# A two-layer decoder: experts chosen and slots numbered in the attention stream, expert rows gathered by a slot table and scattered to token order

## The chip, the cores and the metric

The kernel runs on one core of a Trainium2 chip. Five engines work side by side: PE (TensorE, matrix products), DVE (VectorE), ACT (ScalarE), POOL (GpSimd) and SP (SyncE, which issues most transfers). The metric is the device time of one execution in microseconds (us), as the median of several runs.

## The reference

A decoder of two layers with layer norms behind each part, on 2048 tokens of width 256, with a context of 1601 tokens, in float32. Only the last part is touched in what it computes with; cut to that and to the frame around it:

```python
x = _layernorm(x + _L0_attn_ref(x, ...))        # banded attention and a gelu FFN
x = _layernorm(x + _L0_xattn_ref(x, ctx, ...))
x = _layernorm(x + _L0_ffn_ref(x, ...))         # experts of low rank
x = _layernorm(x + _L1_attn_ref(x, ...))        # self-attention, 16 heads
x = _layernorm(x + _L1_xattn_ref(ctx, ctx, x, mask, ...))
x = _layernorm(x + _L1_ffn_ref(x, ...))

def _L1_ffn_ref(x, gate_w, gate_b, w1, b1, w2, b2):      # D 256, DFF 1024, 8 experts, top 2
    scores = x_flat @ gate_w + gate_b
    topk_vals, topk_idx = jax.lax.top_k(scores, TOP_K)
    topk_probs = jax.nn.softmax(topk_vals, axis=-1)
    combine_w = jnp.zeros((T, N_EXPERTS), x.dtype).at[tok, topk_idx].add(topk_probs)
    h = jax.nn.relu(jnp.einsum('td,edf->etf', x_flat, w1) + b1[:, None, :])
    y = jnp.einsum('etf,efd->etd', h, w2) + b2[:, None, :]
    return jnp.einsum('te,etd->td', combine_w, y)
```

## The kernel before, in words

x is kept twice in SBUF: `x_tok` (16 tiles of 128 tokens, token on the partition) and `x_fm` (feature on the partition). Both attentions of the second layer are one stream, `decoder_attention` with the name d1. A plan written in Python lays all its work out by "pairs" (one key tile of one step); a step is one group of heads for one chunk of 512 queries. When the last step of a chunk is through, `Plan.close_chunks` places the closing work of that chunk over the next pairs: turning, the output product, the residual, the norm of four tiles (`scale`) and the turned copies into x_fm (`fm`). Every engine walks the same list of pairs, so the plan sets each engine's order. The stream has 8 chunks, four of self-attention (segment 0) and four of cross-attention (segment 1).

Behind the stream stand three blocks, with a barrier in front of each: `route` (logits of all 2048 tokens, the two best experts of each, `gates`), `place_tokens` (numbers the 4096 choices so that those of one expert are consecutive and start at a multiple of 128, writes this slot number of every choice to `slots`, and scatters the rows of x into the DRAM tensor `x_slots`, 32 indirect transfers of 128 rows on POOL), and `expert_ffn`. The experts' weights, 16 transfers of 1 MB, are issued by SP: three experts' in `route`, the rest in `place_tokens`. `x_slots` was zeroed much earlier, beside the first layer.

`expert_ffn` works on 39 tiles of 128 slots, each of one expert, which is read from a table at run time (`value_load`, L2504). For tile i: SP loads 128 consecutive rows (`x_rows`, one buffer); PE turns them (`turn_x`), ACT copies them (`copy_x`); PE does the product with w1 (`up`, L2548); DVE copies it to SBUF; PE turns it (`turn_h`); ACT applies bias and relu; PE does the product with w2 (`down`, L2567); DVE adds the bias (L2652, `y_rows`, one buffer); SP stores 128 consecutive rows to `y_slots`. The loop is software-pipelined. PE's and SP's order is

```python
with pe.Fori(0, N - 2) as i:          # PE
    up(i + 1)
    e = expert_of(pe, i)
    turn_x(i + 2)
    down(i, e)
    turn_h(i + 1)
with sp.Fori(0, N - 2) as i:          # SP
    sp.wait_ge(s_xturn, i + 2)
    load(i + 2)
    store(i)                          # waits for the bias add of tile i
```

`up` waits for `s_resident`, which POOL raises for each expert whose weights have landed. Behind the tiles POOL gathers for each tile of tokens the two rows of y by `slots` (32 indirect transfers, `y_two`, four buffers), DVE adds both with their weights (L2663, L2667), makes the statistics (L300, L302) and normalizes (L317), and SP stores the output.

## Time and profile before

| | before |
|---|---|
| time, median of 3 runs (lowest, highest) | 3046.66 us (3045.34, 3050.92) |
| time of the profiled execution, its span | 3047.43 us, 3045.7 us |
| mean granted TensorE clock | 0.948 |
| busy PE / DVE / ACT / POOL | 2741.8 us (90%) / 2004.5 (66%) / 1614.2 (53%) / 302.6 (10%) |
| 2600 to 2674 us (routing, placing) | PE busy 12.00 of 74 us, 300 GB/s of transfers |
| 2674 to 2996 us (39 expert tiles) | PE busy 316.34 of 322 us |
| 2996 to 3046 us (tail) | PE 0, DVE 30.91, POOL 31.07 of 50 us |

Busy times are sums over the span; an engine with a high share need not be what the end waits for in a given stage. A clock of 1.00 is TensorE's full 2.4 GHz, 0.50 its lower level of 1.2 GHz.

### The profile page before, as it was taken

How to read it: one execution, taken by the hardware profiler on the slowest of the kernel's cores; microseconds unless marked ns; L12 is line 12 of the kernel's file. 1: busy time of each engine (PE TensorE's matmuls, PEld its weight loads, DVE VectorE, ACT ScalarE, POOL GpSimd, SP SyncE). 2: the span in 40 equal slices, each digit the busy share in tenths (PEclk: the TensorE clock that was granted, in tenths of full speed). 3: DMA queues.
4: the chain of work that ended last, by engine and by line, in shares of the span. 5: the costliest groups of instructions: out<-in, count | busy, mean ns of one | idle time of the engine just before them, and what ended most of it. 6: DMA issues, size and time to landing. Idle time of an engine off the chain costs nothing. (4 is left out here: it accounts for less than half of the span.)

```text
span 3045.7 us, 85811 instructions
## 1 busy us (share of the span) xinstructions
PE 2741.8 (90%) x35674; PEld 1361.9 (45%) x35675; DVE 2004.5 (66%) x4025; ACT 1614.2 (53%) x3062; POOL 302.6 (10%) x446
## 2 busy tenths in 40 slices
PE   6798978999988988999999999999999998289992
PEld 3575643444545553233333333333343433057672
DVE  4443148888844236889899998999999994222224
ACT  2224223666663222477777777877777778023331
POOL 2117011000110002111000000000000000300004
PEclk9898988999998999799999999999999999699996
DMA  5523032011010004221221221111111110710103
GB/s 160 130 45 110 1 98 82 16 27 40 3 38 13 0 1 136 82 67 39 64 53 29 64 54 38 47 46 57 46 46 46 46 46 2 283 36 31 34 31 91
DMA packets 115181, 173.65 MB, mean 57 GB/s; under 512 B 20139, under 2 KB 90684, under 8 KB 114452
## 3 DMA queue, kind: packets, MB, share of 16 engines
q1 hardware_dynamic: 109012, 160.12, 18.3%
q0 software_dynamic: 5824, 8.49, 0.9%
q8 instruction: 271, 4.44, 0.6%
q14 instruction: 74, 0.60, 0.1%
HBM read 127.63 MB, written 40.51 MB: 55 GB/s over the span
## 5 line engine op out<-in xcount | busy, mean ns | idle before, releaser
L1402 DVE TENSOR_REDUCE d_part_max<-d_ps_m 128x1 f32<-128x512 f32 (+1 forms) x1964 | 1107.6, 622 | 61.1 <-PE d_ps_m L1389 40.3
L1720 ACT ACTIVATE d_prob<-d_ps_s 128x512 f32<-128x512 f32 x1856 | 958.7, 604 | 229.9 <-PE d_ps_s L1579 228.1
L1389 PE MATMUL d_ps_m<-k_st,q_st 97*32 97x512 bf16 (+1 forms) x5296 | 465.9, 356 | 0.4 <-DVE d_part_max L1402 0.4
L1579 PE MATMUL d_ps_s<-q_st,k_st 98*32 98x512 bf16 x5104 | 442.7, 382 | 13.0 <-ACT d_prob L1720 10.7
L784 DVE TENSOR_REDUCE x_part_max<-x_att_ps_m 128x1 f32<-128x512 f32 (+2 forms) x578 | 305.4, 581 | 45.4 <-PE x_att_ps_m L760 19.7
L1025 ACT ACTIVATE x_att_prob<-x_att_ps_s 128x1024 f32<-128x1024 f32 (+3 forms) x296 | 258.2, 921 | 129.9 <-PE x_att_ps_s L906 77.7
L1595 PE MATMUL d_ps_o<-d_prob,a_values 128*32 128x512 f32 x2048 | 264.1, 591 | 0.0
L1579 PEld LDWEIGHTS d_ps_s<-q_st,k_st 98*32 98x32 bf16 x5104 | 136.5, 96 | 265.3 <-ACT d_prob L1720 165.6
L1389 PE MATMUL d_ps_m<-q_st 97*32 97x512 bf16 (+1 forms) x2560 | 225.2, 357 | 0.0
L1389 PEld LDWEIGHTS d_ps_m<-k_st,q_st 97*32 97x32 bf16 x5296 | 140.8, 96 | 173.9 <-issue 70.3
L1595 PE MATMUL d_ps_o<-d_prob,x_values 128*32 128x512 f32 x1664 | 214.7, 592 | 0.2 <-ACT d_prob L1720 0.2
L1579 PE MATMUL d_ps_s<-q_st 98*32 98x512 bf16 x2320 | 202.1, 381 | 4.3 <-ACT d_prob L1720 3.9
L906 PE MATMUL x_att_ps_s<-q_st,k_st 98*32 98x512 bf16 (+3 forms) x2368 | 193.1, 358 | 13.1 <-DMA q_st<-x_neg_row 6.3
L760 PE MATMUL x_att_ps_m<-k_st,q_st 97*32 97x512 bf16 (+4 forms) x2312 | 201.8, 342 | 2.7 <-DVE x_part_max L784 1.5
L2601 ACT ACTIVATE l1f_h_cols<-l1f_ps_t,l_b 128x128 f32<-128x128 f32 x312 | 84.7, 382 | 136.8 <-PE l1f_ps_t L2559 136.8
L2567 PE MATMUL l1f_ps_y<-l_w,l1f_h_cols 128*128 x624 | 143.4, 383 | 2.2 <-ACT l1f_h_cols L2601 2.2
L2548 PE MATMUL l1f_ps_h<-l_w,l1f_x_cols 128*128 x312 | 142.3, 599 | 1.3 <-ACT l1f_x_cols L2592 0.7
L939 PE MATMUL x_att_ps_o<-x_att_prob,v_grp 128*32 128x512 f32 (+3 forms) x1184 | 139.2, 541 | 0.4 <-ACT x_att_prob L1025 0.4
L2646 DVE COPY l1f_h_rows<-l1f_ps_h 128x512 f32<-128x512 f32 x78 | 53.9, 692 | 126.1 <-PE l1f_ps_h L2548 126.1
L2567 PEld LDWEIGHTS l1f_ps_y<-l_w,l1f_h_cols 128*128 128x128 f32 x624 | 116.7, 192 | 17.8 <-issue 2.9
L1579 PEld LDWEIGHTS d_ps_s<-q_st 98*32 98x32 bf16 x2320 | 62.0, 96 | 115.1 <-ACT d_prob L1720 68.5
L1389 PEld LDWEIGHTS d_ps_m<-q_st 97*32 97x32 bf16 x2560 | 67.9, 96 | 83.7 <-issue 33.4
(337 smaller groups left out, 3304.4 us busy)
## 6 DMA issues: line engine op xcount, KB each, us to landing
k_st<-parts_k SPq DMA_DIRECT2D x90, 256.0 KB, 5.3
k_st<-parts_k SPq DMA_DIRECT2D x90, 208.0 KB, 4.6
l_w<-in_l_w SPq DMA_DIRECT2D x16, 1024.0 KB, 14.5
q_st<-parts_q SPq DMA_DIRECT2D x48, 256.0 KB, 4.6
q_st<-parts_q SPq DMA_DIRECT2D x192, 64.0 KB
q_st<-parts_k SPq DMA_DIRECT2D x30, 256.0 KB
q_st<-parts_k SPq DMA_DIRECT2D x30, 208.0 KB
parts_q<-a_proj_parts SPq DMA_DIRECT2D x16, 384.0 KB, 2.5
```

Source lines behind the costliest of these rows:

```text
L760: mm = pe.matmul(out[q:q + COLUMNS, :], q_st[0:rows, slot, j, start:start + COLUMNS], k_st[0:rows, slot, j, k:k + w], start=(half == 0), s ...
L784: dve.tensor_reduce(self.part[:, h * QT + a, i:i + 1], bank[:, 0:w], AX.X, ALU.max).then_inc(s_read, 1)
L906: mm = pe.matmul(bank[q:q + COLUMNS, hh, q0:QC], k_st[0:ROW_MAX + 1, bass.ds(slot(g), 1), h, key:key + COLUMNS], q_st[0:ROW_MAX + 1, bass. ...
L939: mm = pe.matmul(ps_o[32 * j:32 * j + 32, q0:QC], v_grp[:, kt, j, :], prob[:, k % 2, j, q0:QC], start=(i == 0), stop=(i == n - 1), skip_gr ...
L1025: act.activation(prob[:, k % 2, 2 * u:2 * u + 2, q0:QC], bank[:, :, q0:QC], ACT.Exp, scale=scale).then_inc(s_prob, 1)
L1389: mm = pe.matmul(bank[q:q + COLUMNS, 0:w], self.query(s, h, ROW_MASK + 1, a * P + q, COLUMNS), self.key(s, h, ROW_MASK + 1, k, w), start=T ...
L1402: dve.tensor_reduce(self.part[:, h * QT + a, i:i + 1], bank[:, 0:w], AX.X, ALU.max).then_inc(s_read, 1)
L1579: mm = pe.matmul(ps_s[n % len(ps_s)][k:k + COLUMNS, :], maxima.key(s, h, ROW_MAX + 1, kt * P + k, COLUMNS), maxima.query(s, h, ROW_MAX + 1 ...
L1595: mm = pe.matmul(ps_o[32 * j:32 * j + 32, :], value_block(segments[si].values, kt, g * GH + j), prob[:, p % 2, j, :], start=(i == 0), stop ...
L1720: act.activation(prob[:, p % 2, h, :], ps_s[n % len(ps_s)][:, :], ACT.Exp, scale=scale).then_inc(s_prob, 1)
L2548: mm = pe.matmul(ps_h[hh][:, :], x_cols[:, m, :], w1_sb[:, bass.ds(e, 1), m, hh * QC:(hh + 1) * QC], start=(m == 0), stop=(m == DT - 1))
L2567: mm = pe.matmul(ps_y[:, 0:D], h_cols[:, f, :], w2_sb[:, bass.ds(e, 1), f, :], start=(f == 0), stop=(f == FT - 1))
```

## The change

The routing moves into the stream. For each chunk of segment 1 the plan places, behind its closing work: a store of the finished x_tok tiles to a DRAM tensor `x_rows` in token order (SP), the logits (PE, DVE), the choice of two experts (11 DVE operations), the ranks (16 small bf16 products on PE that count earlier choices of the same expert), the slot numbers (5 DVE operations), and 8 indirect transfers on POOL that write two ids of every choice (its row of x, its row of y, in 64 bytes) into a table `slot_rows` at its slot. For the last chunk the 8 transfers stand at the start of the expert block. Every expert has a fixed region of 16 tiles in the table, so numbering needs no totals; the tables of tiles (expert, region) are made in the expert block. The blocks `route` and `place_tokens` are gone, and the zeroed 5 MB of x_slots give way to 1.2 MB of zeros in the id table.

In the expert block SP issues all weights, raises `s_resident` itself behind these issues, and later loads the y rows of the tail with plain transfers; POOL gathers the x rows of each tile by ids and scatters the y rows to token order by ids; ACT reads the tile's place in the table and issues the transfers of the ids. PE's order in the loop is the same. In the tail ACT multiplies the second row by its weight and does the last normalization, POOL adds, and DVE does the rest. The stream's own projection weights give up their buffer for a shared one.

The diff, cut to its core:

```diff
 # Plan.close_chunks
+            if si == 1:
+                after = start + (11 if k == len(self.chunks) - 1 else 13)
+                for a in range(QT):
+                    self.tasks[start + 11 + a].append(("keep_x", c, a))
+                    self.tasks[after + a].append(("logit", c, a))
+                for stage in range(Routing.CHOICE):
+                    self.tasks[after + QT + stage].append(("choose", c, stage))
+                self.tasks[after + QT + Routing.CHOICE + 1].append(("rank", c))
+                for stage in range(Routing.SLOTS):
+                    self.tasks[after + QT + Routing.CHOICE + 1 + stage].append(("slot", c, stage))
+                if k < len(self.chunks) - 1:
+                    self.tasks[after + QT + Routing.CHOICE + 1 + Routing.SLOTS].append(("place", c))
...
+class Routing:
+    def logits(self, pe, t, bank):
+        for m in range(DT):
+            mm = pe.matmul(bank[:, 0:E], self.x_fm[:, m, t * P:(t + 1) * P], self.gate.w[:, m, :],
+                           start=(m == 0), stop=(m == DT - 1))
+        mm.then_inc(self.s_product, 1)
+    def ranks(self, pe, c, bank):
+        pe.wait_ge(self.s_gates, 2 * (c + 1))
+        pe.matmul(bank[:, 0:width], self.cst["before"][:, :], flat, start=True, stop=False, skip_group_check=True)
+        for j in range(1, 2 * QT):
+            pe.matmul(bank[:, j * E:width], self.cst["ones"][:, :], flat[:, 0:width - j * E], start=False,
+                      stop=(j == 2 * QT - 1), skip_group_check=True)
+        for j in range(2 * QT):
+            mm = pe.matmul(bank[:, width:width + E], self.cst["ones"][:, :], flat[:, j * E:(j + 1) * E],
+                           start=(j == 0), stop=(j == 2 * QT - 1), skip_group_check=True)
+        mm.then_inc(self.s_count, 1)
+    def place(self, pool, c, s_cleared):
+        pool.wait_ge(self.s_slots, c + 1)
+        for n in range(c * 2 * QT, (c + 1) * 2 * QT):
+            pool.indirect_dma_start(self.inverse, bass.IndirectOffsetOnAxis(self.slots[:, n:n + 1], 0),
+                                    self.ids[:, n, :], None).then_inc(self.s_placed, 16)
+    def keep_x(self, sp, t):
+        sp.dma_start(self.x_rows[1 + t * P:1 + (t + 1) * P, :], self.x_tok[:, t, :]).then_inc(self.s_kept, 16)
...
 # expert_ffn, SP
-            sp.wait_ge(s_scatter, 16 * 2 * NT)
-            load(0)
-            sp.wait_ge(s_xturn, 1)
-            load(1)
-            with sp.Fori(0, N - 2) as i:
-                sp.wait_ge(s_xturn, i + 2)
-                load(i + 2)
-                store(i)
-            store(N - 2)
-            store(N - 1)
+            load_expert_biases(sp, t["l1_b1"], t["l1_b2"], b1_sb, b2_sb, s_biases)
+            load_experts(sp, t["l1_w1"], t["l1_w2"], w1_sb, w2_sb, s_expert)
+            for e in range(E):
+                sp.wait_ge(s_expert[e], 32)
+                sp.sem_inc(s_resident, 1)
+            sp.wait_ge(s_stored, 16 * N)
+            for n in range(NT):
+                if n >= DEPTH:
+                    sp.wait_ge(s_sum, n - DEPTH + 1)
+                sp.dma_start(y_two[:, n % DEPTH, :, :], y_dram[1 + 2 * n * P:1 + 2 * (n + 1) * P, :]
+                             .rearrange("(p s) n -> p s n", s=2)).then_inc(s_two[n % DEPTH], 16)
...
 # expert_ffn, ACT
+            def gather_ids(i, first=False):
+                if not first:
+                    act.wait_ge(s_row, 16 * i)
+                act.dma_start(x_ids[:, :], ids_of(i)).then_inc(s_x_ids, 16)
+            def scatter_ids(i, first=False):
+                if not first:
+                    act.wait_ge(s_stored, 16 * i)
+                act.dma_start(y_ids[:, :], ids_of(i)).then_inc(s_y_ids, 16)
-            with act.Fori(0, N - 2) as i:
+            with act.Fori(1, N - 3) as i:
                 copy_x(i + 2)
+                gather_ids(i + 3)
+                scatter_ids(i)
                 relu(i + 1)
...
+            for n in range(NT):
+                share(n)
+                if n % 4 == 3 and n > 4:
+                    norm.root(act, n // 4 - 1)
+                if n >= 8:
+                    normed(n - 8)
...
 # expert_ffn, POOL
-            for e in range(E):
-                pool.wait_ge(s_expert[e], 32)
-                pool.sem_inc(s_resident, 1)
...
+            routing.place(pool, NQ - 1, None)
+            pool.wait_ge(routing.s_kept, 16 * NT)
+            def gather(i, first=False):
+                pool.wait_ge(s_x_ids, 16 * (i + 1))
+                if not first:
+                    pool.wait_ge(s_xturn, i)
+                pool.indirect_dma_start(x_rows[:, :], None, routing.x_rows,
+                                        bass.IndirectOffsetOnAxis(x_ids[:, 0:1], 0)).then_inc(s_row, 16)
+            def scatter(i):
+                pool.wait_ge(s_y_ids, 16 * (i + 1))
+                pool.wait_ge(s_y, i + 2)
+                pool.indirect_dma_start(y_dram, bass.IndirectOffsetOnAxis(y_ids[:, 1:2], 0), y_rows[:, :],
+                                        None).then_inc(s_stored, 16)
+            gather(0, first=True)
+            gather(1)
+            for i in range(N - 2):
+                gather(i + 2)
+                scatter(i)
+            scatter(N - 2)
+            scatter(N - 1)
+            for n in range(NT):
+                pool.wait_ge(s_share, n + 1)
+                pool.tensor_tensor(x_tok[:, n, :], x_tok[:, n, :], y_two[:, n % DEPTH, 1, :],
+                                   ALU.add).then_inc(s_second, 1)
...
 # expert_ffn, DVE, for each tile of tokens in the tail
-                dve.scalar_tensor_tensor(out=x_tok[:, t, :], in0=y_two[:, t % DEPTH, 0, :],
-                                         scalar=part[:, 0, t:t + 1], in1=x_tok[:, t, :], op0=ALU.mult,
-                                         op1=ALU.add).then_inc(s_first, 1)
-                dve.scalar_tensor_tensor(out=x_tok[:, t, :], in0=y_two[:, t % DEPTH, 1, :],
-                                         scalar=part[:, 1, t:t + 1], in1=x_tok[:, t, :], op0=ALU.mult,
-                                         op1=ALU.add).then_inc(s_sum, 1)
+                dve.wait_ge(s_second, n + 1)
+                dve.scalar_tensor_tensor(out=x_tok[:, n, :], in0=y_two[:, n % DEPTH, 0, :], scalar=part[:, 0, n:n + 1],
+                                         in1=x_tok[:, n, :], op0=ALU.mult, op1=ALU.add).then_inc(s_sum, 1)
```

What stands on POOL from the end of the stream on, before. `x_slots` is the tensor of scattered rows, `l1f_y_two` the two gathered rows of y; the branches are the ends of blocks:

```order
L2100 MEMSET l1r_order 128x1 x8
L2030 UNCONDITIONAL_BRANCH
L2427 UNCONDITIONAL_BRANCH
L2432 DMA x_slots<-x_tok,l_slots 4992x256 x32
L2337 UNCONDITIONAL_BRANCH
L2615 UNCONDITIONAL_BRANCH
L2627 DMA l1f_y_two<-y_slots,l_slots 128x256 x32
L2464 UNCONDITIONAL_BRANCH
```

POOL has no transfer while the tiles run. The same place of POOL after the change, with the first round of tiles; `slot_rows` is the table of ids, `y_rows` the DRAM tensor of y in token order:

```order
L2749 UNCONDITIONAL_BRANCH
L1479 DMA slot_rows<-l_ids,l_slots 19328x16 x8
L2759 DMA l1f_x_rows<-x_rows,l1f_x_ids 128x256 x3
L2765 DMA y_rows<-l1f_y_rows,l1f_y_ids 4097x256
L2759 DMA l1f_x_rows<-x_rows,l1f_x_ids 128x256
```

From here scatter (L2765) and gather (L2759) alternate: the gather for tile i+3 stands behind the scatter of tile i, and both on one engine.

SP in the expert block before, with the loop written once (the rows between L2519 UNCONDITIONAL_BRANCH and COMPARE_AND_BRANCH; ISA and REGISTER_ALU work out addresses and counts):

```order
L2509 DMA l1f_x_rows<-x_slots 128x256 x2
L2519 UNCONDITIONAL_BRANCH
L2519 ISA
L2509 ISA
L2509 DMA l1f_x_rows<-x_slots 128x256
L2512 REGISTER_ALU
L2513 ISA
L2513 DMA y_slots<-l1f_y_rows 128x256
L2519 REGISTER_ALU
L2519 COMPARE_AND_BRANCH
L2513 DMA y_slots<-l1f_y_rows 128x256 x2
L2527 DMA out<-x_tok 128x256 x16
```

The loads and stores of the tiles are SP's here, and the weights (L2442, L2443) stand in the two blocks ahead. After the change SP has the weights in this block and nothing of the loop; the eight pairs of L2513 and L2514 are the weights of the eight experts, of which one pair stands here:

```order
L2591 UNCONDITIONAL_BRANCH
L2519 DMA l_b<-in_l_b 128x64
L2520 DMA l_b<-in_l_b 128x2048
L2513 DMA l_w<-in_l_w 128x2x1024
L2514 DMA l_w<-in_l_w 128x8x256
...
L2602 DMA x_fm<-y_rows 128x512 x16
L2606 DMA out<-x_tok 128x256 x16
```

The increments of `s_resident` stand between the last weight and the first y load (L2602).

## Rows read from the trace of the kernel before

A timeline row has the start and the length in us, the engine (SPq is SP's transfer issue, PEld PE's weight load), the line, the operation and output<-inputs by name; in brackets the idle time before it and what ended it. A windows row has from:to and length, then busy time and count of PE, PEld, DVE, ACT and POOL, the granted PE clock, the busy share of the DMA engines and GB/s. A chain row has start, length and what. "DMA to landing" is from the start of the issue.

**Rows 1.** Windows: the stretch of the expert tiles

```profile
2674.00:2996.00 322.00, 316.34 (x1326) 218.61 (x1324) 70.51 (x117) 100.90 (x352) 0.00 (x0) 0.99 0.10 31
```

**Rows 2.** Timeline of one period of the tiles

```profile
2690.06 0.42 DVE L2652 TENSOR_TENSOR l1f_y_rows<-l1f_ps_y,l_b 128x256 f32<-128x256 f32 x1 [3.09 <-PE l1f_ps_y L2567]
...
2690.66 0.37 SPq L2513 DMA_DIRECT2D y_slots<-l1f_y_rows  x1
2691.58 0.35 SPq L2509 DMA_DIRECT2D l1f_x_rows<-x_slots  x1
...
2693.64 0.14 PEld L2537 LDWEIGHTS l1f_ps_x<-ident,l1f_x_rows 128*128 128x128 f32 x1 [0.36 <-issue]
2693.95 0.38 PE L2537 MATMUL l1f_ps_x<-ident,l1f_x_rows 128*128 128x128 f32 x2
...
2694.47 0.38 ACT L2592 ACTIVATE l1f_x_cols<-l1f_ps_x 128x256 f32<-128x256 f32 x1 [1.91 <-PE l1f_ps_x L2537]
...
2698.04 0.42 DVE L2652 TENSOR_TENSOR l1f_y_rows<-l1f_ps_y,l_b 128x256 f32<-128x256 f32 x1 [3.09 <-PE l1f_ps_y L2567]
```

**Rows 3.** The tile l1f_x_rows: its loads, from issue to landing

```profile
DMA to landing us min/median/max: 1.9/2.0/2.2
```

**Rows 4.** Timeline where the stream ends and the routing blocks begin

```profile
2597.60 1.66 ACT L1738 ACTIVATE x_fm<-d_ps_m 128x256 f32<-128x256 f32 x4 [4.95 <-PE d_ps_m L1640]
...
2600.36 0.36 SPq L2448 DMA_DIRECT2D l_b<-in_l_b  x1
```

**Rows 5.** Timeline of SP at its last weight issue

```profile
2641.04 1.11 SPq L2443 DMA_DIRECT2D l_w<-in_l_w  x1
```

**Rows 6.** Chain of waits at the first expert tile

```profile
2674.97 5.42 PE l1f_ps_h L2548 x8
```

**Rows 7.** Timeline where the scatters of rows begin on POOL

```profile
2627.66 0.18 DVE L2417 CAST l_slots<-l1p_slot_f 128x32 uint32<-128x32 f32 x1
...
2628.14 1.16 POOL L2432 DMA_INDIRECT x_slots<-x_tok,l_slots  x1 [27.48 <-DVE l_slots L2417]
...
2629.60 0.98 POOL L2432 DMA_INDIRECT x_slots<-x_tok,l_slots  x1 [0.30 <-issue]
```

**Rows 8.** Timeline of the end of the tiles and the tail

```profile
2994.10 0.42 DVE L2652 TENSOR_TENSOR l1f_y_rows<-l1f_ps_y,l_b 128x256 f32<-128x256 f32 x1 [7.94 <-PE l1f_ps_y L2567]
...
3000.75 0.48 DVE L2663 SCALAR_TENSOR_TENSOR x_tok<-l1f_y_two,l1f_part,x_tok 128x256 f32<-128x256 f32 x1 [6.23 <-DMA l1f_y_two<-y_slots,l_slots]
...
3001.79 0.43 DVE L300 BATCH_NORM_STATS2 l1f_rn_stat<-x_tok 128x6 f32<-128x256 f32 x1
3002.25 0.18 DVE L302 BATCH_NORM_AGGREGATE l1f_rn_mean_var<-l1f_rn_stat 128x2 f32<-128x6 f32 x1
```

**Rows 9.** Windows: a plain step of the stream, and one closing a chunk

```profile
2411.57:2446.33 34.76, 34.65 (x581) 13.96 (x577) 33.07 (x69) 27.34 (x53) 0.00 (x0) 1.00 0.18 51
2446.33:2487.74 41.41, 41.30 (x653) 16.38 (x645) 38.16 (x84) 29.53 (x60) 1.26 (x2) 1.00 0.15 43
```

**Rows 10.** The tile l1f_y_two: POOL's 32 gathers, from issue to landing

```profile
DMA to landing us min/median/max: 2.7/2.8/3.4
```

**Rows 11.** Line L2504: ACT's reads of the table of tiles (min/median/max ns)

```profile
L2504 ACTq TENSOR_LOAD <-l_tile_expert x39: 274/279/477, 2680.7 to 2979.9; - x39
```

**Rows 12.** Timeline of DVE in the choosing of experts, first and eleventh operation

```profile
2609.87 0.22 DVE L2119 TENSOR_REDUCE l1r_best<-l1r_logit 128x8 f32<-128x64 f32 x1
...
2612.44 0.23 DVE L2125 TENSOR_TENSOR l_gates<-l1r_same,l1r_first 128x64 f32<-128x64 f32 x1
```

**Rows 13.** POOL's groups by line and shape: its adds in the stream

```profile
L1785 POOL TENSOR_TENSOR x_tok<-x_tok,d_bo 128x256 f32<-128x256 f32 x32 | 25.8, 821 | 1.2
```

**Rows 14.** Timeline of PE at the last tile

```profile
2988.54 5.40 PE L2567 MATMUL l1f_ps_y<-l_w,l1f_h_cols 128*128 x16 [2.18 <-ACT l1f_h_cols L2601]
```

**Rows 15.** Windows of two stretches with little work on PE

```profile
2584.00:2594.00 10.00, 6.49 (x76) 2.89 (x76) 3.93 (x12) 2.06 (x5) 0.00 (x0) 1.00 0.01 2
2989.50:2991.50 2.00, 2.00 (x6) 1.63 (x5) 0.00 (x0) 0.09 (x1) 0.00 (x0) 0.50 0.00 0
```

More of the change, by code:

```diff
@@ L1228, in __init__ @@
         self.place_entries()
-        self.tasks = [[] for _ in range(self.total + 32)]
+        self.tasks = [[] for _ in range(self.total + TAIL)]
         self.unit_list, self.v_tiles = [], 0
@@ L1312, in set_ring @@
         self.banks, self.order = banks, []
-        for p in range(self.total + 32):
+        for p in range(self.total + TAIL):
             if p < self.total:
@@ L1316, in set_ring @@
             self.order += [("out", s) for s in range(len(self.steps)) if self.out_at[s] == p]
-            self.order += [task for task in self.tasks[p] if task[0] in ("turn", "prod", "fm", "unit", "v")]
+            self.order += [task for task in self.tasks[p] if task[0] in ("turn", "prod", "fm", "unit", "v", "logit", "rank")]
         self.index = {step: r for r, step in enumerate(self.order)}
@@ L1529, in _ @@
                 sp.dma_start(bo_sb[:, si, :], t[f"{seg.name}_bo"].to_broadcast((P, D))).then_inc(s_wo, 16)
-            for p in range(plan.total + 32):
+            for p in range(plan.total + TAIL):
                 for s in range(1, len(plan.steps)):
@@ L1672, in v_product @@
                 mm.then_inc(s_vmm, 1)
-            for p in range(plan.total + 32):
+            for p in range(plan.total + TAIL):
                 if p < plan.total:
@@ L1703, in _ @@
                         v_product(task)
+                    elif task[0] == "logit":
+                        n = task[1] * QT + task[2]
+                        pe.wait_ge(s_xfm, NT + n + 1)
+                        bank_free(task)
+                        routing.logits(pe, n, plan.bank(task))
+                    elif task[0] == "rank":
+                        bank_free(task)
+                        routing.ranks(pe, task[1], plan.bank(task))
         @block.scalar
@@ L1756, in split @@
                                bias=bias).then_inc(s_high, 1)
-            for p in range(plan.total + 32):
+            for p in range(plan.total + TAIL):
                 if p < plan.total:
@@ L1802, in _ @@
             pool.memset(segments[1].values[:, :], 1.0).then_inc(s_ones, 1)
-            for p in range(plan.total + 32):
+            routing.make_tables(pool)
+            for p in range(plan.total + TAIL):
                 for task in plan.tasks[p]:
@@ L1893, in add_value_bias @@
                                   vb_sb[:, :].rearrange("p (h d) -> p h d", d=SH), ALU.add).then_inc(s_vout, 1)
-            for p in range(plan.total + 32):
+            for p in range(plan.total + TAIL):
                 if p < plan.total:
@@ L2493, in expert_ffn @@
         s_resident = sem("resident")
-        s_part, s_first, s_sum, s_out = map(sem, ("part", "first", "sum", "out"))
+        s_table, s_tables, s_x_ids, s_y_ids, s_delta, s_top = map(sem, ("table", "tables", "x_ids", "y_ids", "delta", "top"))
+        s_part, s_second, s_sum, s_shift, s_share, s_out = map(sem, ("part", "second", "sum", "shift", "share", "out"))
         s_two = [sem(f"two{i}") for i in range(DEPTH)]
@@ new lines, in _ @@
+            link(dve.tensor_reduce(tiles[:, :], over[:, :, :], AX.X, ALU.add))
+            link(dve.tensor_copy(end[:, 0:1], tiles[:, 0:1]))
+            for e in range(1, E):
+                link(dve.tensor_tensor(end[:, e:e + 1], end[:, e - 1:e], tiles[:, e:e + 1], ALU.add))
+            link(dve.tensor_scalar(tiles[:, :], tiles[:, :], -1.0, float(NT), ALU.mult, ALU.add))
+            link(dve.tensor_scalar(ladder[:, :], grid[0:1, :, :].rearrange("p e n -> p (e n)")[:, 0:EXPERT_TILES],
+                                   1.0 / P, None, ALU.mult))
```

400 lines of the change are left out of this document (235 added, 165 removed).

## The prediction

> **What bounds the kernel now.** I read the busy shares first: PE 90%, DVE 66%, ACT 53%, POOL 10%. That is an average over stages, so the stages that the change touches were read one by one, by windows and by the timeline.
>
> The expert tiles: over 322 us PE is busy for 316 at a granted clock of 0.99 [rows 1]. One tile is as long as from one bias add to the next, 2698.04 − 2690.06 = 7.98 us [rows 2], so the loop is PE's own work. But the rows of x come late already. The bias add of tile i ends at 2690.48, SP issues the store of y at 2690.66 and, behind it, the load of x rows for tile i+3 at 2691.58; the load takes 2.0 us [rows 3], lands at 2693.6, and PE turns these rows at 2693.95 [rows 2]. The reader is to see that at most 0.3 us is spare there, and PE's weight load for the turn, from 2693.64, already needs a part of it. Any lengthening of "bias add, store, load" is paid on PE in every tile.
>
> The stretch ahead of the tiles: the last x_fm copy of the stream ends at 2597.60 + 1.66 = 2599.26, SP's first issue of the routing blocks is at 2600.36, a barrier of 1.1 us [rows 4]; SP's last weight issue ends at 2642.15 [rows 5], and the first up product starts at 2674.97 [rows 6]. PE waits nearly all of that for the numbering, the zeroed table and the scatters, which start at 2628.14 [rows 7].
>
> The tail: from the last bias add's end (2994.52) to the span's end at 3045.7 are 51.2 us, set by POOL's 32 gathers, one after another (DVE waits 6.23 us for the first two) [rows 8].
>
> The stream: PE has 34.65 of 34.76 us busy in a step and 41.30 of 41.41 in one where a chunk is closed [rows 9]: PE-bound, with DVE at 92 to 95%.
>
> **The loop of tiles, the term that decides.** After the change POOL issues scatter(i) and then gather(i+3) from one queue, and waits for bias add i in front of both. POOL starts 0.30 after the DVE instruction that it waits for (2627.84 to 2628.14), a first indirect DMA after a wait takes 1.16 and one behind another 0.98, with 0.30 between them [rows 7]. A gather of 128 rows lands 2.8 after its start (2.7 to 3.4) [rows 10]. So from the bias add's end to the rows' landing: 0.30 + 1.07 (the middle of 0.98 and 1.16) + 0.30 + 2.8 = 4.47; the weight load of the turn, 0.14 [rows 2], is then uncovered, with a little for waking PE 0.18: 4.65 us. Before, PE turned 3.47 us after the bias add (2693.95 − 2690.48). From the turn to the next bias add's end, PE's down product and DVE's add stand unchanged: 2698.46 − 2693.95 = 4.51. The new period is 4.65 + 4.51 = 9.16 us, 1.18 more, in the 36 tiles whose gather stands behind a scatter (3 to 38): **+42 us**. What is late next: turn_x, hence down, hence the next bias add, so the delay doesn't shrink. Bounds: everything at its shortest (0.98, 2.7) gives 0.99 a tile, +36; at its longest (1.16, 3.4) 1.87, +67. I take the middle of the issue and the median of the landing.
>
> The row that speaks for this price is the gather's 2.8 us against the plain load's 2.0 [rows 3, 10]. The Trainium skill ("DMA: Bandwidth & Descriptors", Latency and other measured facts) gives a first byte of about 1 us on GpSimd's path and 0.6 on Sync's and ScalarE's, 0.4 apart, where these rows have 0.8; by it, as an estimate, a tile would lose 0.78, the loop +28, and the sum would end at −10 instead of +4.
>
> The ids of a tile: ACT does, between copy_x and relu, two table reads of 0.28 [rows 11] and two DMA issues. The copy ends 0.90 after the turn (2694.85) [rows 2]; with issues at SP's pitch of 0.92 [rows 2] the y ids start 2.1 to 2.4 after the turn and, at 2.0 to land [rows 3], are there at 4.1 to 4.4. POOL wants them 4.51 + 0.30 = 4.81 after it. They are hidden with 0.4 to 0.7 us to spare; if that cover is gone, each us is paid once a tile. ACT's relu stands behind these issues, but what it reads is turned by PE only behind down, later than both issues. The x ids come a round earlier.
>
> **Ahead of the tiles.** The last chunk's routing stays behind the stream's last copy: logits about 1.2; 11 choosing operations, each 0.255 after the last (2609.87 to 2612.44 is eleven of them, here on half as wide a tile) [rows 12], 2.8; the rank products with their waits about 2.2 by the stream's product price below; five slot operations 1.3. That is 7.5: 2606.8, and with the same barrier of 1.1 the expert block starts at 2607.9. There SP issues all 18 weight and bias DMAs, and only behind them come its waits that raise s_resident. Today the same 18 issues take from 2600.36 to 2642.15, 41.8 us [rows 4, 5]; without the scatters beside them I take 39 (38 to 42). The first up product waits for that: 2607.9 + 39 + 0.1 = 2647.0, against 2674.97: **−28 us** (−25 to −29). POOL's eight placements (8 × 1.27), the landing (3.4), the ids (2.3) and the first gather (3.1) end at about 2627 and hide under the weights. If the gate of SP were not there, they would be the path.
>
> **The tail.** Bias add's end 2994.52, scatter 0.30 later, landing 2.8 to 3.4, a plain load of y (2.0 for half the size, I take 2.3), ACT's share (0.38, as the copy in [rows 2]), POOL's add 0.82 [rows 13] and small gaps: DVE starts at about 3001.5. Then 16 tiles of one multiply-add 0.48, statistics 0.43 and aggregate 0.18 [rows 8] with gaps, 1.2 each, since one multiply-add less than before is in them: 19.2, and three scale groups of 0.4: 3021.9. Root, reciprocal, shift (some 0.3 each) and four normalizations on ACT (0.42 each, from the copy in [rows 2]) take about 3, the last store 2.0: end at 3026.9, **−19 us** (−15 to −20). POOL's add of 0.82 and ACT's two operations a tile fit under DVE's 1.2.
>
> **The stream.** Closing a chunk adds 72 matmuls and 6.65 us to a step (41.41 − 34.76) [rows 9], 0.092 each. A chunk's routing adds 24 small matmuls, 2.2 us on PE, and 21 DVE operations of about 0.22 [rows 12], 4.6. PE would be at 43.5, DVE at 42.8: PE still bounds, but two nearly full engines that wait for each other lose something, so I take 3 between 2.2 and 4.6, for three chunks: **+9** (0 if the step has slack that a window doesn't show; +14 if DVE's time is paid; +21 if each chunk also waits once). SP's stores of x, POOL's placements and the smaller zero fill lie beside idle queues; uncovered, the placements would cost 10 a chunk, but nothing in the stream waits for them.
>
> **Sum** against the profiled execution, whose time of 3047.43 is 0.8 over the median of the runs: 42 − 28 − 19 + 9 = +4, 3051.5, or about **3051** as a median. The loop's loss and the two gains nearly cancel: with 38 us gained elsewhere, the break-even is a delay of 38/36 = 1.06 us a tile, close under my 1.18. A difference of 0.2% (6.1 us) is about what a measurement of this kernel tells from none, so 3040.6 to 3052.8 counts as the same.
>
> **Rivals.**
> (a) The gather is in time: if a gather stood ahead of its scatter in effect, or landed in 2.0, the period stays near 7.98, and the time is 3047 − 28 − 19 + 9 = 3009. For it: PE's slack in the turn isn't zero. Against: the order on POOL is fixed, and 2.8 is the median of 32 gathers [rows 10]. 0.13. A landing half-way between the two rows, at 2.4 us, would make the delay 0.78 and the time 3037; no gather of [rows 10] took less than 2.7, so 0.04. That is the case of the Trainium skill's two first-byte figures.
> (b) The other side, slower beyond doubt: the y ids come late. Scatter then starts late, and gather with it. It decides from an issue pitch on ACT of about 1.2 us instead of 0.92; with 0.5 to 1.0 us more a tile the time is 3070 to 3087. For it: four register steps and two reads stand in front of these issues. Against: the 0.4 to 0.7 us. 0.13.
> (c) PE's clock falls in the new idle time of each tile. At 2988.54, after a wait of 2.18 us, the down product took 5.40 instead of 3.6, and the granted clock stood at 0.50, its lower level of 1.2 GHz [rows 14, 15]; 1.8 × 36 gives +64, about 3116. Against: in 2584 to 2594 PE was busy for only 6.49 of 10 us at a granted clock of 1.00 [rows 15], and here it would be busy for some 87%. 0.05. The Trainium skill ("TensorE: Matmul & The Clock Gate", A second HAM failure mode) tells of a kernel whose short idle times between groups of products made the clock swing; the rows above show both outcomes in this kernel.
> (d) The start isn't held by SP's issues: the first up product stands at about 2629, 18 us sooner, 3033. Against: the waits are behind the issues in SP's program. 0.06.
> (e) The stream hides all of its new work (3042, 0.05) or pays DVE's time in full and a wait in each chunk (3063, 0.06).
>
> **Chances.** The forecast, with its own range 3040 to 3067, has 0.48: of it 0.02 counts as faster, 0.22 (up to 3053) as the same, 0.24 as slower. (a) with its half-way case gives 0.17 to faster; (b) and (c) 0.18 to slower; (d) 0.05 to faster and 0.01 to the same; (e) 0.02 to faster, 0.03 to the same, 0.06 to slower. Together: faster 0.26, same 0.26, slower 0.48. The range takes in (a) and (b), 3006 to 3088, and leaves out the clock.
>
> **What the changed profile would show.** Right: period of tiles 9.0 to 9.3, PE's idle time in front of the turn of x with the gather as releaser, clock near 1.00; first up product at about 2656 (the stream's +9 included) behind SP's increments; the tail about 32 us from the last bias add; steps with routing some 3 us longer. Wrong: period under 8.5, or idle time in front of down; scatter waiting for y ids; a stretch of the loop at the lower clock; first up product long ahead of SP's last weight issue. The sum hangs above all on one landing time that is multiplied by 36: 0.2 us in it are 7 us of the total.

## The result and the profile after

The change makes the kernel slower: 3083.86 us median (3083.07 to 3088.99, four runs) against 3046.0 of the kernel before in the same job, a ratio of 1.0125 (95% interval 1.0112 to 1.0138). The profiled execution took 3083.19 us with a span of 3081.4, 35.7 us more than before.

The span falls into five stretches that both traces mark: up to the norm of the first closed chunk, from there to the norm of the last, to the first up product, to the start of the last bias add, to the end.

| stretch | before | after | difference | predicted |
|---|---|---|---|---|
| start to first closed chunk (POOL's d_inv) | 1477.81 | 1480.06 | +2.3 | 0 |
| first to last closed chunk | 1117.53 | 1129.22 | +11.7 | +9 |
| last closed chunk to first up product | 79.63 | 52.94 | -26.7 | -28 |
| first up product to last bias add | 319.13 | 385.12 | +66.0 | +42 |
| last bias add to the end | 51.6 | 34.1 | -17.5 | -19 |
| sum | 3045.7 | 3081.4 | +35.7 | +4 |

The two gains came nearly as forecast. The loop of tiles takes 24 of the 32 us that the forecast missed. Windows of the kernel after, the whole loop and its middle (columns as in [rows 1]):

```profile
2662.20:3047.80 385.60, 329.33 (x1324) 216.74 (x1324) 70.54 (x117) 99.60 (x350) 73.01 (x75) 0.99 0.13 35
2700.00:2980.00 280.00, 239.32 (x975) 157.90 (x975) 52.03 (x86) 72.22 (x254) 55.48 (x57) 1.00 0.10 27
```

PE is busy for 85% of the loop, where [rows 1] had 98%, and its granted clock stays at 0.99 to 1.00: the work is the same, and PE waits. What it waits for is in the chain of waits; one period of it in the kernel after (start, length, what):

```profile
2873.74 0.44 DVE l1f_y_rows L2835
2874.17 0.02 issue
2874.20 0.02 POOLq L2764
2874.21 0.52 issue
2874.73 0.02 POOLq L2758
2874.75 0.19 issue
2874.94 0.98 POOL y_rows L2765
2875.93 0.30 issue
2876.23 2.78 DMA l1f_x_rows<-x_rows,l1f_x_ids
2879.01 0.12 issue
2879.13 0.43 PE l1f_ps_x L2616 x2
2879.57 3.62 PE l1f_ps_y L2646 x16
```

Before, this stretch was a chain of PE's products alone. Now each period is bias add, scatter, gather, landing, turn, down, and again bias add: 9.68 us (2883.42 - 2873.74) instead of 7.98. The reader is to see two things that the forecast didn't have: 0.77 us between the bias add's end and POOL's start, with two pieces of the sequencer in it (L2764 is the wait for the bias add; L2758 is the next gather's wait for the turn of x, which the trace has ahead of the scatter), and both turns of x (0.43) in front of down, since PE now has nothing else to overlap them with. The granted clock of 1.00 is that of the profiled execution; in single periods of kernels 4 and 9 it fell (see kernel 9).

The first tile's start, timeline of the kernel after:

```profile
2637.82 13.01 ACTq L2703 DMA_DIRECT2D l1f_x_ids<-slot_rows  x2
2649.89 0.66 PE L2616 MATMUL l1f_ps_x<-ident,l1f_x_rows 128*128 128x128 f32 x2 [30.55 <-DMA l1f_x_rows<-x_rows,l1f_x_ids]
2662.22 6.07 PE L2627 MATMUL l1f_ps_h<-l_w,l1f_x_cols 128*128 x8 [11.67 <-SPq L2597]
```

The first up product waits for SP (L2597 is its increment of s_resident), 40.5 us behind the first issue of the block at 2621.71, as forecast (39). But the rows of the first tile come at 2649.9, not at 2627: ids and gather are slow beside the weights.

Two smaller costs. The norm of the routed chunks, POOL's timeline, in the kernel before and in the one after:

```profile
2179.17 1.04 POOL L1797 TENSOR_TENSOR d_inv<-d_variance,d_power 128x4 f32<-128x4 f32 x1
2325.75 1.04 POOL L1797 TENSOR_TENSOR d_inv<-d_variance,d_power 128x4 f32<-128x4 f32 x1
```

```profile
2181.33 1.04 POOL L1969 TENSOR_TENSOR d_inv<-d_variance,d_power 128x4 f32<-128x4 f32 x1
2331.84 1.04 POOL L1969 TENSOR_TENSOR d_inv<-d_variance,d_power 128x4 f32<-128x4 f32 x1
```

A chunk behind which one is routed takes 150.5 us instead of 146.6, so 3.9 for each of three chunks. And the zero fill, which the forecast took as free, SP's timeline after:

```profile
239.48 0.68 SPq L2932 DMA_DIRECT2D slot_rows<-zeros  x1
240.19 5.25 SPq L2934 DMA_DIRECT2D slot_rows<-zeros  x1
245.49 0.31 SPq L2936 DMA_DIRECT2D x_rows<-zeros  x1
```

The second fill, though small, holds SP for 5.25 us behind the large one, and the block that closes the first attention starts only then (PE's first product there at 246.34, before at 241.50). About 2 us of it are left at the first closed chunk.

### The profile page after: what moved, and what is told of

It reads as the page before. It is cut to its first block and busy times, and to the rows that moved or that the text cites. A ratio compares the mean times of both kernels' runs of the same rounds, so it can differ in the third digit from the quotient of the medians.

```text
span 3081.4 us, 86427 instructions
## 1 busy us (share of the span) xinstructions
PE 2756.1 (89%) x35766; PEld 1365.1 (44%) x35767; DVE 1994.9 (65%) x4029; ACT 1628.7 (53%) x3090; POOL 361.2 (12%) x513
## 5 line engine op out<-in xcount | busy, mean ns | idle before, releaser
L909 PE MATMUL x_att_ps_s<-q_st,k_st 98*32 98x512 bf16 (+3 forms) x2368 | 194.0, 360 | 11.7 <-DMA q_st<-x_neg_row 5.8
L2627 PE MATMUL l1f_ps_h<-l_w,l1f_x_cols 128*128 x312 | 142.9, 601 | 12.3 <-SPq L2597 11.7
L2835 DVE TENSOR_TENSOR l1f_y_rows<-l1f_ps_y,l_b 128x256 f32<-128x256 f32 x39 | 16.6, 425 | 190.9 <-PE l1f_ps_y L2646 190.9
```

The source lines that it names most:

```text
L909: mm = pe.matmul(bank[q:q + COLUMNS, hh, q0:QC], k_st[0:ROW_MAX + 1, bass.ds(slot(g), 1), h, key:key + COLUMNS], q_st[0:ROW_MAX + 1, bass. ...
L2627: mm = pe.matmul(ps_h[hh][:, :], x_cols[:, m, :], w1_sb[:, bass.ds(e, 1), m, hh * QC:(hh + 1) * QC], start=(m == 0), stop=(m == DT - 1))
```

## The experiments

All kernels start from the changed one. Times without an interval are single runs, of which the traces are read.

**1. The order of two waits.**

```diff
-                pool.wait_ge(s_y_ids, 16 * (i + 1))
                 pool.wait_ge(s_y, i + 2)
+                pool.wait_ge(s_y_ids, 16 * (i + 1))
```

> The changed kernel with the two waits of a scatter in the other order: first for the bias add, then for the ids. Theory (the chain from bias add to scatter to gather to turn sets the period, and 0.47 us of it is that the wait for the bias add stands in an instruction of its own ahead of the transfer, so that preparing the transfer begins only when it is over): POOL starts the scatter 0.30 after the bias add instead of 0.77, the period goes from 9.69 to 9.22 us, 36 x 0.47 = 17 us less, about 3067. Rival (0.77 is what a scatter needs after any wait): period 9.69, 3084.

Measured 3064.78 us, ratio to the kernel before 1.0061 (1.0044 to 1.0077), 19 less than the changed kernel; 27 of the 38 periods are 9.05 to 9.30 us. Timeline of this kernel, from two rounds:

```profile
2722.89 0.42 DVE L2835 TENSOR_TENSOR l1f_y_rows<-l1f_ps_y,l_b 128x256 f32<-128x256 f32 x1 [4.25 <-PE l1f_ps_y L2646]
...
2723.59 0.98 POOL L2765 DMA_INDIRECT y_rows<-l1f_y_rows,l1f_y_ids  x1 [6.90 <-DVE l1f_y_rows L2835]
...
2870.13 0.35 ACTq L2708 DMA_DIRECT2D l1f_y_ids<-slot_rows  x1
...
2871.77 0.42 DVE L2835 TENSOR_TENSOR l1f_y_rows<-l1f_ps_y,l_b 128x256 f32<-128x256 f32 x1 [4.35 <-PE l1f_ps_y L2646]
...
2872.63 0.98 POOL L2765 DMA_INDIRECT y_rows<-l1f_y_rows,l1f_y_ids  x1 [7.06 <-DVE l1f_y_rows L2835]
```

In 31 of the 39 rounds POOL now starts 0.28 after the bias add's end instead of 0.77, as in the first round shown (2723.59 against 2723.31). In the other eight it starts 0.34 to 0.44 after it, as in the second (2872.63 against 2872.19). This remainder has another owner: the chain of waits leads there from POOL to the y ids, which land at 2871.86, with the same 0.52 and 0.19 behind them (start, length, what):

```profile
2870.13 1.73 DMA l1f_y_ids<-slot_rows
...
2871.90 0.52 issue
...
2872.44 0.19 issue
2872.63 0.98 POOL y_rows L2765
```

The penalty has moved to the ids' wait. Where the ids land 0.49 us or more before the bias add's end it is hidden; where they land 0.33 to 0.43 before it, a part of it shows. The theory holds; the ids are right behind.

**2. Gather ahead of scatter.**

```diff
             gather(1)
-            for i in range(N - 2):
-                gather(i + 2)
+            gather(2)
+            for i in range(N - 3):
+                gather(i + 3)
                 scatter(i)
+            scatter(N - 3)
```

> The changed kernel with POOL's order in the loop turned round: the gather for tile i+3 ahead of the scatter of tile i instead of behind it. Theory (x rows are late because their gather stands behind a scatter that waits for the bias add): the gather goes out as soon as its ids are there, the period falls to 8.0 to 8.3 us with the x ids next in line, about 3084 - 36 x 1.5 = 3030 (3022 to 3034). Rival 1 (a gather beside scatters lands late whatever the order, or the ids are the limit): period above 8.8, over 3050. Rival 2 (scatter now comes late behind a waiting gather and holds the next bias add): the idle time moves in front of the bias add, period 8.6 to 9.2.

Measured 3015.41 us, ratio 0.9893 (0.9877 to 0.9910): 68 us less than the changed kernel, and faster than the kernel before. The period is 7.98 in all but the first and the last two tiles. The expected 3030 was 15 too high: it counted 1.5 us a tile, and 1.70 and the excess of the longer periods came back. Timeline of one round:

```profile
2868.31 0.38 PE L2616 MATMUL l1f_ps_x<-ident,l1f_x_rows 128*128 128x128 f32 x2
...
2869.67 0.35 ACTq L2703 DMA_DIRECT2D l1f_x_ids<-slot_rows  x1
...
2871.47 0.96 POOL L2759 DMA_INDIRECT l1f_x_rows<-x_rows,l1f_x_ids  x1 [4.87 <-DMA l1f_x_ids<-slot_rows]
...
2872.39 0.42 DVE L2837 TENSOR_TENSOR l1f_y_rows<-l1f_ps_y,l_b 128x256 f32<-128x256 f32 x1 [3.09 <-PE l1f_ps_y L2646]
...
2873.60 0.98 POOL L2765 DMA_INDIRECT y_rows<-l1f_y_rows,l1f_y_ids  x1 [1.17 <-DVE l1f_y_rows L2837]
...
2876.29 0.38 PE L2616 MATMUL l1f_ps_x<-ident,l1f_x_rows 128*128 128x128 f32 x2
```

The gather goes out as soon as its ids are there, 0.9 us before the bias add, and by its 2.8 its rows land at about 2874.3, 2 us before their turn. The scatter still starts 0.79 after the bias add's end, and nobody waits for it. So the loop's whole loss came from the place of the gather in POOL's queue; both rivals fall.

**3. The count of resident experts raised between the issues, and the large fill last.**

```diff
-            load_experts(sp, t["l1_w1"], t["l1_w2"], w1_sb, w2_sb, s_expert)
-            for e in range(E):
-                sp.wait_ge(s_expert[e], 32)
-                sp.sem_inc(s_resident, 1)
+            for e in range(E + 2):
+                if e < E:
+                    load_expert(sp, e, t["l1_w1"], t["l1_w2"], w1_sb, w2_sb, s_expert)
+                if e >= 2:
+                    sp.wait_ge(s_expert[e - 2], 32)
+                    sp.sem_inc(s_resident, 1)
```

> The changed kernel with SP raising the count of resident experts between its weight issues (behind the issues of expert e it waits for expert e-2), and with the large zero fill issued last of the three fills instead of first. Theory (first up product waits for SP's last issue): it comes 30 us behind the first weight issue instead of 40.5, when the first rows are turned and copied; the next tiles then wait for ids and gathers that share the transfer engines with the weights, so of 10 us some 3 to 8 are kept. Fill: the closing of the first attention starts 5 us earlier, and 2 us are left of that at the start of the stream. Together 3084 - 5 to - 10 = 3074 to 3079. Rival (first rows are as late as the weights, and the fill's 5 us have another cause): 3084.

Measured 3082.79 us, ratio 1.0121 (1.0104 to 1.0138). The small fills now take SP 0.44 and 0.35, and the first closed chunk stands at 1477.34 instead of 1480.06: that part holds. The first up product does come 30.4 us behind the block's first issue at 2618.74, but nothing is kept of it. Timeline of this kernel:

```profile
2649.16 6.17 PE L2629 MATMUL l1f_ps_h<-l_w,l1f_x_cols 128*128 x8 [1.01 <-ACT l1f_x_cols L2674]
...
2660.84 0.69 PE L2618 MATMUL l1f_ps_x<-ident,l1f_x_rows 128*128 128x128 f32 x2 [5.50 <-DMA l1f_x_rows<-x_rows,l1f_x_ids]
...
2670.57 0.44 PE L2618 MATMUL l1f_ps_x<-ident,l1f_x_rows 128*128 128x128 f32 x2 [3.26 <-DMA l1f_x_rows<-x_rows,l1f_x_ids]
```

PE now waits for the rows of tiles 1 and 2. SP's gate and the slow ids stand side by side, and taking away the gate alone gives next to nothing; for the start that is the rival's half. For the fill the other kernels say the same as this one: in the four profiled executions with the large fill first (changed kernel, 1, 2 and 4) the first closed chunk stands at 1479.1 to 1483.0, in the seven with it last at 1473.8 to 1477.4.

**4. More work on PE in one chunk, on DVE in the next.**

```diff
-        for m in range(DT):
+        for m in list(range(DT)) * (2 if t // QT == 0 else 1):
...
+        if c == 1 and stage == Routing.CHOICE - 1:
+            for n in range(2 * Routing.CHOICE - 1):
+                self.link(dve, dve.tensor_tensor(self.spare[:, :, :], self.same[:, :, :], self.same[:, :, :], ALU.mult))
```

> The changed kernel with the logits of the first routed chunk computed twice (8 more float32 products on PE) and 11 more operations like those of the choice on DVE in the second routed chunk; outputs are the same. Theory (a step of the stream with routing is as long as PE's work): the first chunk's interval grows by what the products take, 150.5 to about 151.8 us (8 x 0.16), the second by less than 0.5. Rival (DVE's work or its chain sets it): first chunk the same, second +2.5 (11 x 0.225).

One run, 3086.93 us. The interval behind the first routed chunk went from 150.51 to 152.29 (+1.78), that behind the second from 150.52 to 154.29 (+3.77). Windows of the logits' line alone in that first interval, in the changed kernel and in this one (busy time and count of PE and of PEld, then clock, share and rate):

```profile
2179.00:2328.00 149.00, 2.35 (x16) 2.09 (x16) 1.00 0.18 51
2181.00:2330.00 149.00, 4.14 (x32) 3.88 (x32) 1.00 0.18 51
```

Each float32 product is two instructions on PE, and the eight more take 1.79 us of PE, 0.22 each and not 0.16: the interval grows by just that. So PE's work is paid at its own time, as the theory says. The eleven operations take 2.4 us on DVE, one behind another at a pitch of 0.23, and cost 3.77, which the theory denied and the rival put at 2.5. Neither holds alone: work on either engine is paid, and DVE's, placed in one block, at over its own time.

**5 and 6. The weights in another rhythm** (with gathers first and the large fill last). SP issues two experts, raises their counts, waits for the rows of tile 1, and issues the rest one by one (5) or without waiting for each transfer (6):

```diff
+            for e in range(E):
+                load_half(sp, e, 0, t["l1_w1"], t["l1_w2"], w1_sb, w2_sb, s_expert)
+                if e > 1:
+                    sp.wait_ge(s_expert[e], 16)
+                load_half(sp, e, 1, t["l1_w1"], t["l1_w2"], w1_sb, w2_sb, s_expert)
...
+                if e == 1:
+                    sp.wait_ge(s_row, 32)
```

> Gathers ahead of scatters (as in e2_gather_first), the large zero fill last (as in e3_resident), and the weights in another rhythm: SP issues the biases and the first two experts, raises the count for each as it lands, waits until the rows of tile 1 are in, and then issues the other twelve transfers of 1 MB one at a time, each when the one before has landed. Theory (the first tiles are late because their ids and rows share the transfer engines with 16 MB of weights: 6 us to land instead of 2.7): first up product 20 us behind the block's start instead of 40, tiles at 8.0 to 8.5 us from then on; 3015 - 2 - 18 = 2995 (2990 to 3003). Rival (the ids' table is late for another reason, or the remaining weights slow as many tiles later): no better than 3010.

> As e5_paced, but from the rows of tile 1 on the other six experts' weights are issued without waiting for landings. Theory (contention on landing): the tiles in the 30 us after that stand at 10 to 14 us instead of 8, some 8 to 15 us more than e5_paced. Rival (ids and rows are only slow behind a long queue at the start): as e5_paced.

Measured 3013.24 us, ratio 0.9897 (0.9881 to 0.9914), for kernel 5, and 3011.97 in one run of kernel 6. The first up product comes some 23 us behind the block's first issue, near the expected 20, and the gain is given back in the tiles that follow. Timeline of kernel 5:

```profile
2641.22 6.05 PE L2637 MATMUL l1f_ps_h<-l_w,l1f_x_cols 128*128 x8 [0.97 <-ACT l1f_x_cols L2682]
...
2677.36 0.43 PE L2626 MATMUL l1f_ps_x<-ident,l1f_x_rows 128*128 128x128 f32 x2 [2.65 <-DMA l1f_x_rows<-x_rows,l1f_x_ids]
...
2687.91 0.44 PE L2626 MATMUL l1f_ps_x<-ident,l1f_x_rows 128*128 128x128 f32 x2 [2.17 <-DMA l1f_x_rows<-x_rows,l1f_x_ids]
```

In kernel 5 the first five periods are 8.9 and then 10.4 to 11.0 us, as long as weights flow, even one transfer at a time; in kernel 6 two are 10.5 and 14.6, and then all are 7.98. So the tiles are late beside the weights, as both theories say, but pacing doesn't cure it: my 2995 was wrong, the rival's "no better than 3010" came, and 6 is as fast as 5 where its theory had it 8 to 15 us slower.

**7. The routing tasks at every second pair** (on top of 5).

```diff
-                    self.tasks[after + QT + stage].append(("choose", c, stage))
+                    self.tasks[after + wide * (QT + stage)].append(("choose", c, stage))
```

> As e5_paced, with the routing tasks of the first three chunks at every second pair of the plan instead of at every pair. Theory (PE and DVE are nearly full over the whole stream, so work added is paid wherever it stands): a chunk's interval stays 3.9 us above that of the kernel before (150.5 against 146.6), the time as e5_paced. Rival (only the crowding behind the closing work is paid): 1 to 2 us above it, 6 to 9 us off the total.

Measured 3010.34 us, ratio 0.9890 (0.9874 to 0.9907). The three intervals fall by 0.15, 0.35 and 0.96 us, 1.5 of 11.7. The theory holds: what is added is paid almost wherever it stands. As a difference of whole times, 2.9 us, this isn't clear of the runs' spread.

**8. Ids loaded once, six tiles ahead** (on top of 6).

```diff
-            def gather_ids(i, first=False):
+            def load_ids(i):
+                if i >= RING:
+                    act.wait_ge(s_stored, 16 * (i - RING + 1))
+                act.dma_start(ids[:, i % RING, :], ids_of(i)).then_inc(s_ids[i % RING], 16)
...
             def scatter(i):
-                pool.wait_ge(s_y_ids, 16 * (i + 1))
                 pool.wait_ge(s_y, i + 2)
```

> As e6_unpaced, with the ids of a tile loaded once into a ring of eight buffers, six tiles ahead, and used by its gather and by its scatter; ACT issues one transfer of ids a tile instead of two, and a scatter waits for the bias add alone. Theory (beside the weights both ids and rows are late, one behind the other): the tiles of that stretch wait for the rows alone, which have nearly a period of 8 us to land, so 8 to 15 us of the loss come back: 3012 - 8 to - 15 = 2997 to 3004. Rival (rows beside the weights are late by themselves): 3008 to 3012.

Measured 3000.05 us, ratio 0.9846 (0.9829 to 0.9862), 12 less than kernel 6. Timeline:

```profile
2665.38 0.96 POOL L2756 DMA_INDIRECT l1f_x_rows<-x_rows,l1f_ids  x1 [3.42 <-PE l1f_ps_x L2628]
...
2673.39 0.96 POOL L2756 DMA_INDIRECT l1f_x_rows<-x_rows,l1f_ids  x1 [3.33 <-PE l1f_ps_x L2628]
```

POOL now waits for PE's turn, not for ids; the periods are 7.98 to 8.1 from the first tile on, though SP's last weight is issued at 2673.6 and lands at 2685, and a gather's landing reaches 6.7 there. The edit also writes ACT's loop out instead of looping it, which wasn't run by itself.

**9. The same with the gather behind the scatter again.**

> As e8_ring, but with the gather of tile i+3 behind the scatter of tile i, as in the changed kernel; no ids are on the way in the loop, and the scatter waits for the bias add alone. Theory (POOL starts 0.30 after the bias add when that is the only wait): period 0.30 + 0.98 + 0.30 + 2.78 + 0.12 + 4.72 = 9.20 us; 36 x (9.20 - 7.98) = 44 us over e8_ring, about 3045. Rival (0.77 belongs to a scatter after any wait): 9.67, 61 us over e8_ring.

One run, 3059.75 us, 60 over kernel 8. Taken as a total, that is the rival's number, but the trace says otherwise. Timeline:

```profile
2867.56 0.42 DVE L2831 TENSOR_TENSOR l1f_y_rows<-l1f_ps_y,l_b 128x256 f32<-128x256 f32 x1 [4.29 <-PE l1f_ps_y L2658]
2868.26 0.98 POOL L2761 DMA_INDIRECT y_rows<-l1f_y_rows,l1f_ids  x1 [6.93 <-DVE l1f_y_rows L2831]
2869.55 0.96 POOL L2756 DMA_INDIRECT l1f_x_rows<-x_rows,l1f_ids  x1 [0.30 <-issue]
```

With one wait, POOL starts 0.28 after the bias add's end (2867.98), and 24 of the 38 periods are 9.10 to 9.20 us: the theory, and the forecast's 9.16 for the loop. The rest of the 60 are two periods of 13.8 and 14.0 beside the weights (12 us together over 7.98) and ten long ones, on which more below. Four of these twelve, the first two and those of 11.87 and 11.94, hold a stretch at the lower clock. In the one of 11.87 (PE's timeline, and a window in its down product):

```profile
2796.35 0.43 PE L2628 MATMUL l1f_ps_x<-ident,l1f_x_rows 128*128 128x128 f32 x2 [1.84 <-DMA l1f_x_rows<-x_rows,l1f_ids]
2796.67 5.40 PE L2658 MATMUL l1f_ps_y<-l_w,l1f_h_cols 128*128 x16
```

```profile
2797.50:2800.00 2.50, 2.50 (x8) 1.93 (x7) 0.00 (x0) 0.00 (x0) 0.00 (x0) 0.50 0.03 0
```

PE had waited 1.84 us for the rows of tile 16, and the down product behind that wait took 5.40 us at a granted clock of 0.50, where it takes 3.72 at 1.00.

**10. Ring and spreading together.**

> As e8_ring, with the routing tasks of the first three chunks at every second pair as in e7_spread: what the runs so far gave, put together. Theory (the parts don't touch each other): 3000 less the 1.5 us that spreading gave in the three chunks, 2998 to 2999, 1.5 to 1.6% under the kernel before. Rival: the spread tasks collide with the closing work of the next step under the new order, 3002 or more.

Measured 2998.54 us, ratio 0.9853 (0.9836 to 0.9869); the three intervals are those of kernel 7. PE is busy for all of a window of 260 us in its loop. This is the best that the runs point to, 1.5% under the kernel before and 2.8% under the changed one; that it beats kernel 8 is within the spread.

## Why the prediction was right and where it was too small

**The direction and its reason held.** The forecast put the loss where it is: the gather of tile i+3 behind the scatter of tile i on POOL. PE's idle time stands in front of the turn of x with the gather as its end, the clock didn't fall in the profiled execution, and moving the gather ahead (kernel 2) took the loop's loss away whole. The time lies in the range and is slower, but 33 us over the number that was called likeliest, and over the forecast's own range (3040 to 3067). It is inside the whole range because that takes in rival (b), 3070 to 3087, whose late ids didn't happen: that is luck. So is that the loop's +66 keeps under its bound of +67, which stood for a landing of 3.4 us where 2.78 came.

**The step that failed is the sum of a period, 9.16 us.** Term by term from the chain shown above: POOL after the bias add 0.77 instead of 0.30 (+0.47); scatter 0.98 instead of 1.07 (-0.09); landing 2.78 (-0.02); waking PE with the turn's weight load 0.12 instead of 0.18 (-0.06); from the turn to the next bias add's end 4.72 instead of 4.51, since the turn isn't overlapped any more (+0.21; in kernels 2 and 8, where PE doesn't wait for the rows, it is 4.51 again). Together +0.51, which is 9.67. The 0.30 was read from a transfer in [rows 7] and applied to one that stands behind two waits. Kernel 1 took the 0.47 back in 31 of 39 rounds by turning the waits round, kernel 9 in all of them by leaving one out, and gave 9.15. That this is the forecast's 9.16 is in part luck: the turn's 0.21 too little and 0.21 too much in the other terms cancel. 36 periods at 1.70 are 61 of the 66 us; the other 5 are periods that are longer than 9.7.

**Gather against load.** The landing was the term on which I weighed the Trainium skill ("DMA: Bandwidth & Descriptors", Latency and other measured facts), whose two first-byte figures are 0.4 us apart. The trace had 0.8 between the rows, the loop showed 2.78, and the measurement decides: its half-way case of 3037 is out.

**Rival (b), late ids,** didn't happen in the changed kernel, where POOL waits for the bias add in all 39 rounds. It was as near as the forecast said: there the ids land 0.2 to 0.5 us before the bias add's end, and in kernel 1 their wait is next.

**Rival (c), the lower clock,** didn't happen in the changed kernel's profile, where PE's waits of up to 2.1 us left the clock at 1.00. It isn't excluded for the loop: in kernel 4, with the same order on POOL, two periods of 12.1 and 12.4 us have a mean clock of 0.86, and kernel 9 has the four above. In these runs it comes in single tiles, at 1.7 to 1.9 us each (5.40 against 3.72 for a down product, 12.42 against 10.48 for a period), and not in all 36. What decides between the two outcomes isn't shown.

**Ahead of the tiles** the sum was right (-26.7 against -28, the gate of SP 40.5 against 39), but what I wrote of the cover was not. The first rows were to be there by about 2627; with the stream's 9 us that is 2636, and they came at 2649.9, because ids took up to 6.5 us and the first gather 6.1 beside the weights, and one tile's ids wait for the gather before. So rival (d) had no 18 us to give: kernel 3 freed the gate and kept nothing. Kernel 8, with the gate, the rhythm, the order and the ring together, starts early and stays at 7.98; which of the four it could do without wasn't tried.

**The stream** was +11.7 against +9, within its bounds. The price of the products was too low: the eight of the logits are two instructions each and take 2.35 us a chunk, the sixteen of the ranks 0.56 together, so PE's share was 2.9 a chunk instead of 2.2. The other 1.0 of the 3.9 isn't traced to an instruction; kernel 4 shows that DVE's work isn't free beside PE's.

**The fill** was forecast as free and costs 2 us; the cover I named was idle queues, and SP's issue wasn't looked at. Kernel 3 shows it. **The tail** was right within 1.5 us.

## What to carry to other kernels

When a transfer that starts a stage shares an in-order queue with one that waits for the end of that stage, the order in the queue decides: here one exchange of two lines was worth 68 us. Before a delay is multiplied by a loop count, each of its terms wants a row of the same form, waits included. A gate at the start of a stage is worth only as much as the next one beside it leaves; look what else shares the transfer engines with a large load.

## What was not expected of the hardware

A wait can cost differently by its place. A scatter with two waits has one in an instruction of its own (L2764 in the chain above); when that one ends last, POOL starts 0.77 us after the release, be it the bias add (changed kernel) or the ids (kernel 1); in kernel 9, whose scatter has the wait for the bias add alone, 0.28, and in kernel 1, where that wait is the other one of the two, 0.28 as well in 31 rounds. That the preparation of the transfer begins only behind that instruction fits both pieces of the chain, 0.52 and 0.19, but is argued and not shown.

Some gathers land later than the others, and where the gather is on the path, the period is longer by it. In the chain of waits of the changed kernel:

```profile
2787.10 3.51 DMA l1f_x_rows<-x_rows,l1f_x_ids
```

It gives a period of 10.4 instead of 9.68. There are five such periods, those of the gathers of tiles 14, 16, 36, 37 and 38. Counting the choices of the reference by expert (122, 34, 1250, 277, 133, 461, 1088, 731) shows what these tiles hold: 14 and 16 are the last of their experts, with 21 and 5 of 128 slots filled, and 36 to 38 are empty. Their other slots all name row 0, the zero row. The landing goes with the number of such slots: 2.7 to 2.8 us for the full tiles behind the first five, 2.9 to 3.0 for tiles 35, 20 and 29 (37, 51 and 64 slots), 3.5 for 14 and 16, and 3.6 for the empty ones. The scatters of the same tiles, whose padding all goes to one row of `y_rows`, take 2.5 to 2.7 and 3.0 to 3.2 instead of 2.4, in the changed kernel as in kernel 2. Gathers 17 and 19, full tiles right behind the scatters of 14 and 16, land in 3.0 and 3.1, and in kernel 2, where they go first, in 2.7 and 2.8. So transfers of one row many times are the slow ones here; a table with other ids for the padding wasn't tried.

Transfers of 1 KB of ids and of 128 KB of rows, 1.5 to 2.8 us at other times, took 5.0 to 6.7 us beside the weights (changed kernel, first three tiles' ids and first two gathers; kernel 8); the rows took 4.1 to 5.9 even when only one transfer of weights was on the way (kernel 5, 5.9 for the gather at 2671.31 that ends at the turn at 2677.36). And a small fill behind a large one held SP's issue for 5.25 us.
